# The second-layer row moved behind P7 and P3, three groups of operand splits, and another order of VectorE's work in a step

**Profile.** How to read it: one execution, slowest core, us unless ns; L and a number is a source line. 1 busy time by engine, 2 the same in 40 slices (tenths; PEclk the granted TensorE clock), 3 DMA queues, 4 the chain that set the end, 5 groups by cost and what they waited for, 6 DMA issues and landing times.

```text
span 2069.1 us, 34457 instructions
## 1 busy us (share of the span) xinstructions
PE 2008.9 (97%) x13846; PEld 1874.3 (91%) x13846; DVE 1612.3 (78%) x1780; ACT 1180.3 (57%) x1524; POOL 88.0 (4%) x56
## 2 busy tenths in 40 slices
PE   8999999999999999999999999999999999999997
PEld 7999998999989998899988999889999899998997
DVE  7778787787877778778877778877887777878776
ACT  5565555655656556555655556555565565655653
POOL 0001000010000100001000010000100001000000
PEclk9999999999999999999999999999999999999999
DMA  6333332333324332243223432324333343333321
GB/s 213 104 101 112 102 111 94 133 123 101 104 93 143 121 104 92 95 144 130 92 94 101 145 121 94 100 95 158 106 102 103 107 148 101 99 108 117 113 98 41
DMA packets 188017, 230.84 MB, mean 112 GB/s; under 512 B 13266, under 2 KB 152530, under 8 KB 185810
## 3 DMA queue, kind: packets, MB, share of 16 engines
q1 hardware_dynamic: 187858, 228.65, 34.0%
HBM read 220.21 MB, written 8.39 MB: 110 GB/s over the span
## 4 chain that ended last, share of the span: by engine, by line
PE 86%; DVE 11%; ACT 2%; issue 1%; DMA 0%; SPq 0%; POOL 0%; DVEq 0%; ACTq 0%; POOLq 0%
PE ps_out L276 34%; PE ps_pv L267 31%; PE ps_c L267 21%; DVE gate_prod L651 2%; DVE a_src L536 2%; DVE hidl L519 2%; DVE act L637 1%; ACT act L411 1%; DVE s_out L683 1%; DVE a_src L532 1%; DVE s_out L688 1%; DVE act L579 0%; ACT L492 0%; DMA a_src<-shared 0%; DVE act L639 0%
## 5 line engine op out<-in xcount | busy, mean ns | idle before, releaser
L519 DVE TENSOR_TENSOR al<-a_src,ah 128x1536 fp32r<-128x1536 f32 (+2 forms) x258 | 524.8, 2035 | 103.0 <-ACT ah L377 94.4
L267 PE MATMUL ps_pv<-xh,al 128*128 128x256 f32 x2048 | 580.0, 283 | 6.9 <-ACT ps_pv L459 6.9
L267 PE MATMUL ps_pv<-xl,ah 128*128 128x256 f32 x2048 | 579.9, 283 | 0.0
L267 PE MATMUL ps_pv<-xh,ah 128*128 128x256 f32 x2048 | 579.9, 283 | 0.0
L377 ACT CAST ah<-a_src 128x2048 fp32r<-128x2048 f32 x254 | 430.7, 1696 | 43.2 <-PE ps_c L267 38.8
L267 PE MATMUL ps_c<-xh,al 128*128 128x256 f32 x1540 | 436.6, 284 | 7.0 <-DVE act L574 5.1
L267 PE MATMUL ps_c<-xl,ah 128*128 128x256 f32 x1540 | 436.3, 283 | 0.0
L267 PE MATMUL ps_c<-xh,ah 128*128 128x256 f32 x1540 | 436.2, 283 | 0.0
L267 PEld LDWEIGHTS ps_pv<-xh,al 128*128 128x128 f32 x2048 | 393.1, 192 | 13.3 <-ACT ps_pv L459 8.3
L267 PEld LDWEIGHTS ps_pv<-xl,ah 128*128 128x128 f32 x2048 | 393.0, 192 | 5.0
L267 PEld LDWEIGHTS ps_pv<-xh,ah 128*128 128x128 f32 x2048 | 393.0, 192 | 0.0
(11 more groups left out here) (66 smaller groups left out, 2618.9 us busy)
## 6 DMA issues: line engine op xcount, KB each, us to landing
a_src<-shared SPq DMA_DIRECT2D x256, 256.0 KB, 3.5
a_src<-experts SPq DMA_DIRECT2D x256, 256.0 KB, 3.3
raw_wo<-shared SPq DMA_DIRECT2D x128, 256.0 KB, 2.8
raw_wo<-experts SPq DMA_DIRECT2D x128, 256.0 KB, 2.7
x_src<-x_cols SPq DMA_DIRECT2D x32, 256.0 KB, 4.9
x_res<-x_rows SPq DMA_DIRECT2D x8, 1024.0 KB, 8.9
out<-s_out SPq DMA_DIRECT2D x7, 1024.0 KB, 5.8
g_sb<-g_rows SPq DMA_DIRECT2D x1, 2048.0 KB, 8.6
```

What stands on the lines that cost most here:

```text
L267: mm = nc.tensor.matmul(ps[:, a * HALF:(a + 1) * HALF], a_op[ap][:, i, a, k, :], x_op[xp][:, j, k, :], start=(start and a == 0 and k == 0 ...
L519: nc.vector.tensor_tensor(to, of, hi.bitcast(F32), ALU.subtract).then_inc(done, 1)
```

**Timings so far.**

| what | value |
|---|---|
| time, median of 3 | 2071.38 us (2070.06 to 2073.94) |
| profiled execution | 2070.88 us, its span 2069.1 us |
| TensorE busy | 2008.9 us, 97% of the span |
| VectorE busy | 1612.3 us, 78% |
| ScalarE busy | 1180.3 us, 57% |
| GpSimd busy | 88.0 us, 4% |
| mean granted TensorE clock | 0.996 |
| chain that ended last | PE 86%, DVE 11%, ACT 2%, issue 1% |
| DMA | mean 112 GB/s, 34.0% of the engines' span |

**Reference program.**

```python
def _gated_ffn(x, wi0, wi1, wo):
    g = jax.nn.gelu(x @ wi0, approximate=True)
    l = x @ wi1
    return g * l @ wo
share_out = _gated_ffn(hidden_states, sWi0, sWi1, sWo)
...            # expert_out: the same with Wi0[label], Wi1[label], Wo[label]
gate_in = jnp.concatenate([expert_out[:, 0], share_out[:, 0]], axis=-1)
weights = jax.nn.softmax(jax.nn.relu(gate_in @ g0) @ g1, axis=-1)
return expert_out * w0 + share_out * w1      # and x is added to it
```

**Modification.** TensorE's order in a step becomes P1, P5, P6, P2, P7, P3, row, P4. The operands are split in three groups (P5, P1, P6, P2; then P7, P3; then P4), the first two during the step before. VectorE's order in a step changes, ScalarE's follows it, and the batch's extra work goes to a place inside a step, one piece a step; the store and the load of the residual go from the seventh to the eighth step. The wait for each product's operands is gathered in one helper. The core of the diff:

```diff
-GROUPS = [(0, 4), (4, 7)]
-LAST_OF = (P2, P4)
+GROUPS = [(0, 4), (4, 6), (6, 7)]
+LAST_OF = (P2, P3, P4)
...
-    return 4 if m == 0 else m * 2 + (g + 3)
+    return 4 if m == 0 else m * 3 + (g + 2)
...
+                    if net == SHARED and not first and c == STEPS - 1:
+                        store(b - 1)
+                        sp.dma_start(x_res[:, :, :], x_rows[bass.ds(b, 1)].rearrange("b p m d -> (b p) m d")
+                                     ).then_inc(x_res_loaded, 16)
...
+                        sp.wait_ge(a_ready, a_splits(n0 + c, 2))
                         load_a(of, label, ahead % STEPS, c % 2, 1, 1, w_loaded[c % 2])
...
                 product(P2, P2, ps_c11, False).then_inc(p_done[P2], 1)
+                operands(P7)
+                pe.wait_ge(v_copied, n)
+                product(P7, P7, ps_v, False).then_inc(p_done[P7], 1)
+                product(P3, P3, ps_p5, False).then_inc(p_done[P3], 1)
                 pe.wait_ge(hid_ready, n)
                 pe.wait_ge(wo_ready, n)
                 very_last = last and c == STEPS - 1
                 for m in range(2 if very_last else MC):
                     second(m)
-                pe.wait_ge(a_ready, a_splits(n, 1))
-                moving(P7)
-                pe.wait_ge(v_copied, n)
-                product(P7, P7, ps_v, False).then_inc(p_done[P7], 1)
-                product(P3, P3, ps_p5, False).then_inc(p_done[P3], 1)
-                moving(P4)
+                operands(P4)
                 pe.wait_ge(u_copied, n)
...
                     first_x_hi(i)
                 for i in (P7, P4):
                     first_a_hi(i)
+                sc.wait_ge(direct_done, 1)
+                gelu(act[:, GATE, 0, 0:HALF], ps_c11[:, 0:HALF])
                 a_hi(1, 1, 0)
-                for i, done in ((P5, 1), (P6, 2), (P4, 3)):
+                for i, done in ((P5, 1), (P6, 2)):
                     sc.wait_ge(x_sums_done, done)
                     first_x_hi(i)
-                gelu(act[:, GATE, 0, 0:HALF], ps_c11[:, 0:HALF])
-                wo_hi(0, 0)
-
                 sc.wait_ge(direct_done, 4)
+                gelu(act[:, GATE, :, HALF:TOK], ps_pv[:, :, 0:HALF])
+
                 sc.wait_ge(x_sums_done, 4)
                 nc.scalar.copy(x_op[HI][:, P7, :, :], x_src[:, P7, :, :]).then_inc(x_hi_done, 1)
-                gelu(act[:, GATE, :, HALF:TOK], ps_pv[:, :, 0:HALF])
+                a_hi(1, 1, 1)
+                wo_hi(0, 0)
...
                 hid_hi(n - 1, 0, TOK)
                 sc.wait_ge(p_done[P5], n)
                 nc.scalar.copy(p5[:, :, :], halves(ps_p5)).then_inc(p5_saved, 1)
-                a_hi(n, s, 1)
-                if net == SHARED and c == 0:
-                    x_hi(b, 1, n - 1)
                 sc.wait_ge(p_done[P6], n)
                 sc.wait_ge(p5_saved, n)
                 nc.scalar.copy(ps_p5, ps_v).then_inc(v_copied, 1)
+                a_hi(n, s, 2)
+                if n == 1:
+                    first_x_hi(P4)
+                elif net == SHARED and c == 0:
+                    x_hi(b, 2, n - 1)
+                if net == SHARED and c == 4 and not first:
+                    exponentials(b - 1)
+                sc.wait_ge(p_done[P2], n)
+                gelu(act[:, GATE, 0, 0:HALF], ps_c11[:, 0:HALF])
+                sc.wait_ge(p_done[P7], n)
+
+                sc.wait_ge(product_done, n * 3)
+                nc.scalar.copy(ps_c21[:, :], ps_v).then_inc(u_copied, 1)
                 if not very_last:
                     a_hi(n + 1, 1 - s, 0)
+                sc.wait_ge(c22_done, n)
+                sc.wait_ge(c12_done, n)
+                gelu(act[:, GATE, :, HALF:TOK], act[:, GATE, :, HALF:TOK])
                 if new_x:
                     x_hi(b + 1, 0, n)
-                sc.wait_ge(p_done[P2], n)
-                gelu(act[:, GATE, 0, 0:HALF], ps_c11[:, 0:HALF])
+                if not very_last:
+                    a_hi(n + 1, 1 - s, 1)
+                if new_x:
+                    x_hi(b + 1, 1, n)
                 wo_hi(n, s)
                 if not first and c == 0:
                     if net == SHARED:
                         sc.wait_ge(x_ready, x_splits(b, 0))
+                    elif b > 0:
+
+                        sc.wait_ge(out_stored, b * 16)
                     for m in range(MC):
                         copy_out(m)
-                sc.wait_ge(p_done[P7], n)
-
-                sc.wait_ge(product_done, n * 3)
-                nc.scalar.copy(ps_c21[:, :], ps_v).then_inc(u_copied, 1)
-                sc.wait_ge(c22_done, n)
-                sc.wait_ge(c12_done, n)
-                gelu(act[:, GATE, :, HALF:TOK], act[:, GATE, :, HALF:TOK])
...
-                    if c == 3 and net == SHARED and not first:
-                        exponentials(b - 1)
-                    if c == STEPS - 1 and net == SHARED and not first:
-
-                        sc.wait_ge(out_stored, b * 16)
...
+                c11_product(0)
                 difference(P5, P7, P1)
                 dve.wait_ge(x_sums_done, 1)
                 a_lo(1, 1, 0)
                 first_x_lo(P5, 5)
                 first_x_lo(P6, 6)
-
+                dve.wait_ge(gelu_done, 2)
+                nc.vector.tensor_tensor(act[:, LIN, :, HALF:TOK], act[:, GATE, :, HALF:TOK], ps_pv[:, :, HALF:2 * HALF],
+                                        ALU.mult).then_inc(product_done, 1)
                 dve.wait_ge(x_sums_done, 2)
                 difference(P4, P2, P6)
                 difference(P7, P3, P7)
-                first_x_lo(P4, 7)
-                c11_product(0)
+                first_x_lo(P7, 7)
+                a_lo(1, 1, 1)
                 wo_lo(0, 0)
-                dve.wait_ge(gelu_done, 2)
-                nc.vector.tensor_tensor(act[:, LIN, :, HALF:TOK], act[:, GATE, :, HALF:TOK], ps_pv[:, :, HALF:2 * HALF],
-                                        ALU.mult).then_inc(product_done, 1)
...
             def step(n, c, b, net, first, last):
                 s = c % 2
                 very_last = last and c == STEPS - 1
+                new_x = net == EXPERT and not last and c == STEPS - 1
+                first_x = n > 1 and net == SHARED and c == 0
                 c21_product(n - 1)
+                if n == 1:
+                    hid_lo(0, 0, TOK)
                 if not very_last:
                     weight_sums(n + 1, 1 - s, 0)
                     weight_sums(n + 1, 1 - s, 1)
-                hid_lo(n - 1, 0, TOK)
-                if n == 1:
-                    first_x_lo(P7, 8)
+                if first_x:
+                    x_lo(b, 1)
+                if n > 1:
+                    hid_lo(n - 1, 0, TOK)
                 if not very_last:
                     weight_sums(n + 1, 1 - s, 2)
-                a_lo(n, s, 1)
-                if n > 1 and net == SHARED and c == 0:
-                    x_lo(b, 1)
-                if not very_last:
-                    a_lo(n + 1, 1 - s, 0)
-                if net == EXPERT and not last and c == STEPS - 1:
-                    x_lo(b + 1, 0)
+                a_lo(n, s, 2)
+                if first_x:
+                    wo_lo(n - 1, 1 - s)
+                    x_lo(b, 2)
+                if n == 1:
+                    first_x_lo(P4, 8)
+                between(b, net, c, first)
                 dve.wait_ge(hid_ready, n)
                 c11_product(n)
-                wo_lo(n, s)
                 dve.wait_ge(u_copied, n)
                 dve.wait_ge(p5_saved, n)
                 nc.vector.tensor_tensor(act[:, :, 1, HALF:TOK], halves(ps_v), p5[:, :, :], ALU.add).then_inc(c22_done, 1)
                 dve.wait_ge(p_done[P3], n)
                 nc.vector.tensor_tensor(act[:, :, 0, HALF:TOK], halves(ps_p5), p5[:, :, :], ALU.add).then_inc(c12_done, 1)
+                if not very_last:
+                    a_lo(n + 1, 1 - s, 0)
                 dve.wait_ge(gelu_done, n * 3 + 2)
                 nc.vector.tensor_tensor(act[:, LIN, :, HALF:TOK], act[:, LIN, :, HALF:TOK], act[:, GATE, :, HALF:TOK],
                                         ALU.mult).then_inc(product_done, 1)
+                if new_x:
+                    x_lo(b + 1, 0)
+                if not very_last:
+                    a_lo(n + 1, 1 - s, 1)
+                if not new_x:
+                    wo_lo(n, s)
+
+            def between(b, net, c, first):
+
+                if net == EXPERT and c == 2:
+                    gate_half(b, 0, SHARED)
+                if net == SHARED and not first:
+                    if c == 2:
+                        gate_half(b - 1, 1, EXPERT)
+                    if c == 3:
+                        gate_logits(b - 1)
+                    if c == 4:
+                        shift_logits(b - 1)
+                        gate_weights(b - 1)
+                    if c == 5:
+                        combine_shared(b - 1)
+                    if c == 6:
+                        combine_expert(b - 1)
...
-                    if net == EXPERT and c == 3:
```

(39 more changed lines are left out.)

**Predicted.** TensorE was taken to bound the kernel, at 15.54 us of matmuls a step, so only its waits could go: 2071.4 - 34.4 (row) - 6.9 (P6) - 3 (start) + 5 (given back) = 2032 us, range 2025 to 2044 us.

**After the run.**

| | before | after |
|---|---|---|
| time, median of 4 | 2072.66 us (2070.06 to 2074.11) | 2020.38 us (2019.65 to 2021.36) |
| span of the profiled execution | 2069.1 us | 2017.9 us |
| TensorE busy | 2008.9 us, 97% | 1998.2 us, 99% |
| VectorE busy | 1612.3 us, 78% | 1632.7 us, 81% |
| chain that ended last | PE 86%, DVE 11%, ACT 2% | PE 97%, DVE 1%, ACT 0% |

The account below looks back on a forecast made before the run.

Parts of the forecast that it names:

- 44.3 us of waits: TensorE's waits expected to go: 34.4 us of the row, 6.9 us of P6, about 3 us at the start.
- 5 us given back: Losses that could come back: P7 right behind P2, a batch's fifth step and a batch's change; 5 us counted.
- The waits behind the batch's extra work go: Row's 30 waits for VectorE's low half of the hidden tile, four a batch: all 34.4 us should go.
- The ScalarE copy that P6 waited 6.9 us for: ScalarE's copy of P1: the Exp with its table loads leaves the place ahead of it, removing P6's 6.9 us.
- the 2.88 us that were named: In each step the row stands behind P7 and P3, so it comes 2.88 us later.
- The fifth step of a batch: Two table loads, VectorE's work between them and the 2.32 us low half nearly fill it: about 0.5 us a batch.
- At a batch's change: The moving operands' 2.28 us stands in the same place as the fifth step's work; counted within the 5 us.
- P7 directly behind P2: The copy of P6's tile must end within 1.44 us; it takes 0.59 us and ScalarE is free.
- The start: First step, which waited 5.1 us for a product: gains about 3 us, since that product comes first.
- The way to the slow side: New chain doesn't fit in a step, each of 127 steps waits 0.5 us: 2096 us; chance of slower 0.04.

**Why the prediction missed its range, on the fast side.**

The prediction said 2071.4 us, minus 44.3 us of waits, plus 5 us given back: 2032 us. It became 2020.4 us. That the waits go was right; the step that failed is the size of two terms of the sum. What the waits cost beyond the time that TensorE stood still was put at nothing, and it was 11 us; what comes back was put at 5 us, and it was 1.3 us. Both can be counted because a step of pure matmuls takes 15.54 us: between the first and the last full row of second-layer tiles lie 125 steps, in which the kernel lost 51.4 us before and 1.3 us after.

- **The waits behind the batch's extra work go: right.** Before, the second-layer row waited 34.4 us in 30 places for the low half of the hidden tile; after, 1.1 us once, at the kernel's end, where it waited before too. This is the main cause of the gain: VectorE's extra pieces stood between the end of one step and the next hidden tile, whose low half then came 0.6 to 1.9 us after TensorE had reached the row, four times a batch. The ScalarE copy that P6 waited 6.9 us for, behind the Exp, keeps no step of a batch waiting now. It kept none waiting either when the Exp was put back behind the fourth step with the row still moved; so the Exp's new place was not needed for that, once P7 and P3 came sooner.
- **Both parts were credited together; each is enough alone.** With the row, the splits and VectorE's order as after the change, but the extra pieces in lumps behind the steps, the kernel took 2018.3 us; with row, splits and order as before and the pieces spread, away from GpSimd's work, 2019.7 us; with both, 2020.4 us. By time these three can't be told apart (ratios 0.9741, 0.9741 and 0.9749, intervals about 0.003 wide). Each loses at most 1.3 us in 125 steps, and the gain of one can't be added to that of the other. The moved row works by more than the 2.88 us that were named: P7 and P3 come 5.47 us sooner, so that the work hanging on them leaves the end of VectorE's step, and a lump starts 2.4 us sooner.
- **The term that was missing: what stands behind each wait.** The sum took the named waits as the whole loss. But TensorE also loses the overlap with the product ahead: 29 waits of the row cost 0.27 us more each than the profile's idle time says, 7.8 us, and P6's seven waits 0.25 us more each, 1.7 us, together 9.6 us. In a stretch without a wait the first weight load begins 0.28 us before the product ahead ends; behind these waits it begins with the first matmul, whether the weights were waited for (the row) or only the tile that is added onto (P6). And one row, behind a wait of 1.93 us, ran its first 3.5 us at a granted clock of 0.52 and lost another 1.6 us. These losses went along with the waits.
- **The term that was too large: 5 us given back.** The fifth step of a batch was forecast to fill almost to its end with two table loads and VectorE's work between them, at 0.5 us a batch; in the trace the low half for the next P1 ended 2.1 us ahead of it (334.19 against 336.33 us), because ScalarE began the Exp's table load (326.26 us) before VectorE had the logits ready (327.30 us), so that the load cost the chain far less than its 1.28 us. At a batch's change the moving operands' low half ended at 506.76 us, 0.8 us ahead of P1 at 507.55 us: a thin margin that holds costs nothing, and it had been booked as a wait.
- **P7 directly behind P2: put at nothing, and it is what came back.** The copy between them was to end in time because ScalarE is free. It did in all but seven steps, one a batch, where P7 began 0.06 to 0.31 us late and the step lost 0.12 to 0.38 us: these are the 1.3 us. In these steps GpSimd's subtractions stretched VectorE's work, the gate half's last reduction among it, and with it came ScalarE late. With the pieces in lumps, where no reduction meets GpSimd, nothing was lost at P7.
- **The start: 3 us forecast, 1.1 us found.** P1's wait of 5.1 us for a product did go, but P6 then waited 2.9 us for ScalarE's copy of P1, which now stands behind two casts of 1.04 us each. A wait that is first in line hides the next.
- **The way to the slow side** was a chain that doesn't fit in a step. It doesn't occur here, but it is real one edit away: with only the row put back in the new order, the chain took 18.1 us a step, 19.3 us where the clock fell, and the kernel 2460 us.

In sum, against the span's gain of 51.2 us and the 39.3 us forecast: + 3.7 us (1.3 instead of 5 given back), + 9.6 us (the overlap lost behind waits), + 1.6 us (the row at the lower clock), - 1.9 us (the start) and - 1.1 us (the row's wait at the kernel's end, which was counted and stays) make 11.9 us.

**What to carry to other kernels.**

Work of a side engine that isn't periodic belongs where that engine's next date is far away. Here it was enough to move either the work or the date, and once the waits are zero the second move brings nothing. When a wait is priced, look also at the length of what follows it: the overlap with what ran ahead of the wait is lost too. Before placing a piece on VectorE, look at what GpSimd does in that step.

**What the runs showed of the hardware.**

- VectorE instructions beside GpSimd subtractions of 128x512 stretched: the reductions from 0.69 us to 1.66 and 1.78 us, two low halves from about 4.1 us to 6.04 us. With a gate half in that step, seven times in the kernel, this cost 16.7 us; with the gate half two steps later, 0.2 us, though the low halves still took 6.04 us.
- In the kernel before, TensorE's first weight load behind the waits of the row and of P6 was recorded at the same time as its matmul, for a waited-for weight tile (299.87 us) and for a waited-for output tile (329.32 us) alike, instead of 0.12 us ahead of it (922.97 us). A row of 24 matmuls took 5.73 to 5.76 us there instead of 5.47 us.
- With the row put back, TensorE stood idle for 1.93 us ahead of P1 in nearly every step. In nearly every other of them a stretch at a lower granted clock followed (0.60 over P1 at 403.10 us, which took 2.52 us, the engine between its levels of 1.2 and 2.4 GHz); in the steps between it stayed at 1.00 (P1 1.69 us from 422.32 us). In the kernel before, seven waits of 1.92 to 1.93 us lay ahead of a row: six left the clock at 1.00, and one was followed by 3.52 us at 0.52, near the level of 1.2 GHz.
